# State-space phase of a fused block: taps, scaling and gating in place in PSUM, D as a constant diagonal, normalising on ScalarE, slots written out

**Trace summary.** The page is one execution under the profiler, slowest core; times in us unless marked ns, Lnnn a source line. Parts: engine busy times, 40 slices in busy tenths (PEclk is TensorE's granted clock), DMA queues, the critical chain, the costliest instruction groups (busy, mean ns, idle before and its releaser), DMA issues.

```text
span 979.7 us, 11766 instructions
## 1 busy us (share of the span) xinstructions
PE 831.3 (85%) x3576; PEld 665.1 (68%) x3576; DVE 625.3 (64%) x983; ACT 335.4 (34%) x577; POOL 475.6 (49%) x519
## 2 busy tenths in 40 slices
PE   0867976987797768698999899999899998999945
PEld 0645764766475646576888788888688886888834
DVE  6687999699789988355445664534745437543374
ACT  2244335424432553132334233333333332332200
POOL 6067647454655668032425554542745445444323
PEclk9976988898799877798999999999999999999977
DMA  6100020010001002493001010010100010000101
GB/s 237 44 1 1 14 73 12 33 65 21 21 21 65 22 22 76 143 365 126 12 1 43 3 63 23 22 33 32 64 16 27 11 54 31 13 11 23 54 0 43
DMA packets 29388, 47.51 MB, mean 48 GB/s; under 512 B 3104, under 2 KB 11296, under 8 KB 29344
## 3 DMA queue, kind: packets, MB, share of 16 engines
q1 hardware_dynamic: 29344, 46.97, 13.9%
HBM read 38.57 MB, written 8.39 MB: 48 GB/s over the span
## 4 chain that ended last, share of the span: by engine, by line
PE 47%; DVE 4%; SPq 3%; issue 2%; POOL 1%; DMA 1%; ACT 0%; POOLq 0%; DVEq 0%
PE p_u L1314 14%; PE p_m L1328 14%; PE p_g L1314 13%; PE p_f L1305 3%; SPq L1236 2%; SPq L1238 1%; DVE bn L1587 1%; DVE hr L1593 1%; DMA hz<-h_scratch 1%; PE p_f L1382 1%; PE p_x L1287 1%; PE p_x L1296 1%; POOL scl L1491 0%; POOL w_gu L1572 0%; DVE m L1695 0%
## 5 line engine op out<-in xcount | busy, mean ns | idle before, releaser
L1500 POOL TENSOR_TENSOR split_a<-w_gu,split_a 128x512 fp32r<-128x512 f32 x108 | 163.4, 1533 | 185.4 <-ACT split_a L1406 185.4
L1314 PE MATMUL p_g<-turned_hi,split_a 128*128 128x512 f32 (+1 forms) x448 | 153.9, 405 | 15.7 <-issue 9.7
L1314 PE MATMUL p_u<-turned_hi,split_a 128*128 128x512 f32 (+1 forms) x448 | 149.5, 395 | 6.3 <-DVE m L1695 6.3
L1695 DVE TENSOR_TENSOR m<-p_u,g 128x512 f32<-128x512 f32 x56 | 38.6, 690 | 147.9 <-PE p_u L1314 147.8
L1314 PEld LDWEIGHTS p_g<-turned_hi,split_a 128*128 128x128 f32 x448 | 85.8, 191 | 35.9 <-issue 11.9
L1444 ACT CAST m_hi<-m 128x512 fp32r<-128x512 f32 x56 | 34.8, 621 | 204.0 <-DVE m L1695 204.0
L1314 PEld LDWEIGHTS p_u<-turned_hi,split_a 128*128 128x128 f32 x448 | 85.2, 190 | 26.1 <-DVE m L1695 8.3
L341 PE MATMUL p_in<-turned_hi,split_a 128*128 128x512 f32 x160 | 69.6, 435 | 25.4 <-ACT raw L504 24.5
L1314 PE MATMUL p_g<-turned_lo,split_a 128*128 128x512 f32 (+1 forms) x224 | 88.7, 396 | 0.0
L1314 PE MATMUL p_u<-turned_lo,split_a 128*128 128x512 f32 (+1 forms) x224 | 88.2, 394 | 0.0
L1328 PE MATMUL p_m<-split_a,m_hi 128*128 128x512 f32 x224 | 87.3, 390 | 0.7 <-DVE split_b L1606 0.7
(11 more groups left out here) (244 smaller groups left out, 1831.9 us busy)
## 6 DMA issues: line engine op xcount, KB each, us to landing
xin<-x SPq DMA_DIRECT2D x8, 512.0 KB, 4.5
xr<-x SPq DMA_DIRECT2D x16, 256.0 KB, 2.6
h_scratch<-xr SPq DMA_DIRECT2D x16, 256.0 KB, 2.0
hr<-h_scratch SPq DMA_DIRECT2D x4, 1024.0 KB, 5.7
x<-x SPq DMA_DIRECT2D x8, 512.0 KB, 3.8
w_gu<-gate SPq DMA_DIRECT2D x7, 512.0 KB, 9.5
w_gu<-up SPq DMA_DIRECT2D x7, 512.0 KB, 10.2
w_dn<-down SPq DMA_DIRECT2D x7, 512.0 KB, 9.9
```

What stands on the lines that cost most here:

```text
L1314: ins = nc.tensor.matmul(bank[:, :], l[:, f % 2, k, which, :], zts(r, j, k * BT, BT), start=(n == 0), stop=(n == 3 * KD - 1))
L1500: ins = nc.gpsimd.tensor_tensor(gu_lo[:, f % 2, :, w, :], w_gu[:, :, w, cols], gu_hi[:, f % 2, :, w, :].bitcast(F32), ALU.subtract)
L1695: nc.vector.tensor_tensor(m32[:, :], p_u[:, :], g32[:, :], ALU.mult).then_inc(s["m_made"].sem, 1)
```

**Starting point.**

| what | value |
|---|---|
| time, median of 3 runs | 983.73 us (980.9 to 984.41) |
| span of the profiled execution | 979.7 us |
| profiled execution's own time | not given apart from its span |
| busy over the span | PE 831.3 us (85%), DVE 625.3 (64%), POOL 475.6 (49%), ACT 335.4 (34%) |
| state-space phase | about the first 410 us of the span |
| 410 to 980 us (MLP phase) | PE busy 528.23 of 570.00 us, granted clock 0.97 |

**Computes.**

```python
x = layernorm(x); h = rmsnorm(x) * ln1
z, xs, B, C, dt = split(h @ w_in.T)              # 512, 128, 128, 512, 4 columns
xs, B, C = silu(causal_conv4(xs|B|C) + conv_b)   # 4 taps per channel
dt = softplus(dt + dt_bias); cs = cumsum(dt * -exp(A_log))     # in chunks of 128 positions
att = (C B^T) * exp(cs_q - cs_k) (lower triangle) * dt
Y   = att @ xs + exp(cs) * (C @ S) + D * xs      # S: state carried over the chunks, 4 heads
S   = exp(cs_last) * S + (exp(cs_last - cs) * dt * xs)^T B
h   = x + (Y * silu(z)) @ w_out.T
# then rmsnorm, gate/up/down MLP (1792 wide), layernorms, linear + LoRA
```

**Patch.** Only the state-space phase is rewritten; its matrix products stay the same, but for the one with the state, which takes C itself in place of C scaled by exp(cs). In words:

- Convolution: ScalarE copies the projection to `raw` and makes the last tap and the bias in place in the PSUM bank; VectorE adds the three other taps, the first two in place in the bank, the third into `cx`. The bank is held until then.
- D: a constant diagonal `skip` is added to the scores by one operation, in place of four operations of 128 x 128.
- `C @ S` goes first into `p_y`, VectorE multiplies it by exp(cs) in place, and the product with the scores is added to it; GpSimd's scaling of C and both halves of the scaled C go.
- The decay stays in PSUM (`p_d`), and so does the gated output (`p_y`).
- The copy of xs and B goes, and the small product `wd` too.
- The normalising of the block after and of the residual go from VectorE to ScalarE.
- The loop goes: all 16 chunks are written out as slots, each with its share of the next block's projection, and each engine's order is new.

```diff
 # VectorE
-  tensor_scalar(acc, raw[:, n, :, 0:CW], cw_sb[:, n, 0:1], cb_sb[:, n:n+1], mult, add)
-  for k in range(1, TAPS):
-      scalar_tensor_tensor(out=acc, in0=raw[:, n, :, k:k+CW], scalar=cw_sb[:, n, k:k+1], in1=acc, mult, add)
+  def tap(j, g, k):                          # k = 0, 1, 2; sums = the bank of the projection
+      out = sums if k < TAPS - 2 else cxs(j, n * BT, BT)
+      scalar_tensor_tensor(out=out, in0=raw[:, n, :, k:k+CW], scalar=cw_sb[:, n, k:k+1], in1=sums, mult, add)
-  tensor_copy(xb32, cxs(i, 0, 2 * BT)[...])
-  tensor_tensor(wd, dec[:, :, P-1], dtv[...], mult)
-  tensor_tensor(att32, dec, mdt, mult)
-  tensor_tensor(att32, p_s, att32, mult)
-  for h in range(HEADS):
-      scalar_tensor_tensor(out=att32[:, h], in0=ident, scalar=head_sb[:, 1, h:h+1], in1=att32[:, h], mult, add)
+  tensor_tensor(mix, p_d, mdt, mult)
+  tensor_tensor(p_s, p_s, mix, mult)
+  tensor_tensor(att32, p_s, skip, add)
+  tensor_tensor(p_y, p_y, ecs[:, q % 2], mult)              # the state's part, before the scores' part
-  tensor_tensor(y32, p_y, z, mult);  tensor_tensor(y_lo, y32, y_hi, subtract)
+  tensor_tensor(p_y, p_y, z, mult);  tensor_tensor(y_lo, p_y, y_hi, subtract)
-  tensor_scalar(xin[:, u], xin[:, u], lz..., mult, add)     # normalising, 4 a block
-  tensor_scalar(xr[:, u], xr[:, u], keep..., mult, add)     # residual, 1 a chunk
 # ScalarE
+  activation(xin[:, u], xin[:, u], Identity, bias=lz..., scale=lz...)
+  activation(xr[:, u], xr[:, u], Identity, bias=keep..., scale=keep...)
   copy(raw[:, n, :, TAPS-1:], bank(g))
+  activation(bank(g), bank(g), Identity, bias=cb_sb[:, n:n+1], scale=cw_sb[:, n, TAPS-1:TAPS])
-  activation(dec, p_d, Exp)
+  activation(p_d, p_d, Exp)
-  copy(cp_hi, cp32)
 # GpSimd
-  tensor_tensor(cp32, c_of(i, u), ecs, mult)
-  tensor_tensor(cp_lo, cp32, cp_hi, subtract)
 # TensorE
   def project(j, g):
-      wait in_out(j, g - 1)
+      wait tap(j, 3 * (g - 2))  where 3 <= g < 9, else as before
+  def slot(i, q):                            # j = i + 1
+      if q == 0: turn(j, 0)
+      cumulate(i, q); turn_xb(i, q); scores(i, q)
+      if q == 0: turn(j, 1)
+      from_state(i, q); between(i, q)
+      if q == 0: turn(j, 2); turn(j, 3)
+      elif more: project(j, 3 * q - 1)
+      output(*prior(i, q))
+      if more: project(j, 3 * q)
+      if more and q == 3: project(j, 10)
+      new_state(i, q); within(i, q)
+      if more and q == 0: turn_dt(j)
+      if more and q < 3: project(j, 3 * q + 1)
-  with nc.tensor.Fori(1, BLOCKS - 1) as i: body(i, False, True)      # as on every engine
+  for i, q in CHUNKS: slot(i, q)
```

More of the change, by code:

```diff
@@ L211, in cxs, with bank, xb_of @@
+        def bank(g):
+            return p_in[(g + 1) % 2]
         def cxs(i, first, count):
-            return cx[:, bass.ds((i % 2) * CX + first, count)]
+            return cx[:, (i % 2) * CX + first:(i % 2) * CX + first + count]
+        def xb_of(i, n, u):
+            return cxs(i, n * BT + u * P, P)
         def c_of(i, u):
@@ L230, in flat, with prior, following @@
             return v.rearrange("p h q -> p (h q)")
+        def prior(i, q):
+            return (i, q - 1) if q else (i - 1, TILES - 1)
+        def following(i, q):
+            return (i, q + 1) if q + 1 < TILES else (i + 1, 0)
         x_blocks = x.rearrange("(b i c p) d -> b i p c d", b=BATCH, i=BLOCKS, c=CPB)
+        FIRST, FINAL = (0, 0), (BLOCKS - 1, TILES - 1)
+        CHUNKS = [(i, q) for i in range(BLOCKS) for q in range(TILES)]
         @block.sync
@@ L268, in _ @@
                 load_xr(0, u)
[L270 to L273, removed]
-                else:
[L276 to L283, removed]
+            sp.wait_ge(s["zt_ps"].sem, s["zt_ps"].at(0))
+            load_x(1)
+            for i in range(BLOCKS):
+                sp.wait_ge(s["zt_ps"].sem, s["zt_ps"].at(i + 1))
+                if i + 2 < BLOCKS:
+                    load_x(i + 2)
+                elif i + 2 == BLOCKS:
+                    sp.dma_start(xin[:, :, :], h_scratch[0:TILES].rearrange("u p d -> p u d")).then_inc(x_in.sem, 16)
+                else:
                     for n, w in enumerate((gate, up)):
@@ L287, in body @@
                     sp.dma_start(ln2_first[:, :], ln2).then_inc(first_w_in.sem, 16)
[L288 to L295, removed]
+                for q in range(TILES):
+                    store_h(i, q)
+                    if i + 1 < BLOCKS:
+                        sp.wait_ge(h_out.sem, h_out.at(i, 16 * (q + 1)))
+                        load_xr(i + 1, ORDER[q])
             sp.wait_ge(h_out.sem, h_out.at(BLOCKS - 1))
@@ L320, in project @@
[L320 to L344, removed]
@@ new lines, in turn @@
+            def turn(j, u):
+                t.wait_ge(s["normed"].sem, s["normed"].at(j, u + 1))
+                if u == 0:
+                    t.wait_ge(s["in_out"].sem, s["in_out"].at(j - 1, NG - 1))
+                elif u == 1:
+                    t.wait_ge(s["in_out"].sem, s["in_out"].at(j - 1))
+                else:
+                    t.wait_ge(s["zt_lo_made"].sem, s["zt_lo_made"].at(j, u - 1))
+                for k in range(KD):
+                    ins = nc.tensor.transpose(turn_banks[u][:, k * P:(k + 1) * P], xin[:, u, k * P:(k + 1) * P], ident[:, :])
+                ins.then_inc(s["zt_ps"].sem, 1)
@@ new lines, in project @@
+            def project(j, g):
+                kind, col, _ = IN_GROUPS[g]
+                if g == 0:
+                    t.wait_ge(s["zt_lo_made"].sem, s["zt_lo_made"].at(j))
+                elif g == 2:
+                    t.wait_ge(s["dt_abs"].sem, s["dt_abs"].at(j))
+                elif 3 <= g < 3 + CONV:
+                    t.wait_ge(s["tap"].sem, s["tap"].at(j, (TAPS - 1) * (g - 2)))
+                elif g >= 3 + CONV:
+                    t.wait_ge(s["in_out"].sem, s["in_out"].at(j, g - 1))
+                n = 0
+                if kind == "dt":
+                    for z in (zt_hi, zt_lo):
+                        for k in range(KD):
+                            ins = nc.tensor.matmul(bank(g)[0:2 * HEADS, :], wdt[:, k, :], z[:, k, :],
+                                                   start=(n == 0), stop=(n == 2 * KD - 1))
+                            n += 1
+                else:
+                    for k in range(KD):
+                        for l, r in split_passes(wi_hi, wi_lo, zt_hi, zt_lo):
+                            ins = nc.tensor.matmul(bank(g)[:, :], l[:, k, col:col + P], r[:, k, :],
+                                                   start=(n == 0), stop=(n == 3 * KD - 1))
+                            n += 1
+                ins.then_inc(s["in_ps"].sem, 1)
@@ L391, in back, with scores @@
-            def back(i, q):
+            def scores(i, q):
+                t.wait_ge(s["c_hi_made"].sem, s["c_hi_made"].at(i, q + 1))
+                t.wait_ge(s["c_lo_made"].sem, s["c_lo_made"].at(i, q + 1))
+                t.wait_ge(s["b_hi_made"].sem, s["b_hi_made"].at(i, q + 1))
+                t.wait_ge(s["b_lo_made"].sem, s["b_lo_made"].at(i, q + 1))
+                t.wait_ge(s["att_made"].sem, s["att_made"].at(i, q))
+                for n, (l, r) in enumerate(split_passes(b_hi, b_lo, c_hi, c_lo)):
+                    ins = nc.tensor.matmul(p_s[:, :], l[:, :], flat(r[:, :, :]), start=(n == 0), stop=(n == 2))
+                ins.then_inc(s["sc_ps"].sem, 1)
@@ new lines, in from_state @@
+            def from_state(i, q):
+                t.wait_ge(s["s_hi_made"].sem, s["s_hi_made"].at(i, q + 1))
+                t.wait_ge(s["s_lo_made"].sem, s["s_lo_made"].at(i, q + 1))
+                t.wait_ge(s["y_lo_made"].sem, s["y_lo_made"].at(i, q))
+                for h in range(HEADS):
+                    for n, (l, r) in enumerate(split_passes(s_hi, s_lo, c_hi, c_lo)):
+                        ins = nc.tensor.matmul(p_y[:, h * P:(h + 1) * P], l[:, q % 2, h, :], r[:, h, :],
+                                               start=(h == 0 and n == 0), stop=False, skip_group_check=True)
+                ins.then_inc(s["yo_ps"].sem, 1)
@@ L426, in output @@
                 ins.then_inc(s["o_ps"].sem, 1)
-            def body(i, first, more):
-                if not first:
-                    front(i - 1, 3)
-                    back(i - 1, 2)
-                    project(i, IN_AT[3])
-                    output(i - 1, 2)
-                project(i, IN_AT[0][:1])
-                if not first:
-                    back(i, -1)
-                front(i, 0)
-                project(i, IN_AT[0][1:])
-                turn(i + 1)
-                if not first:
-                    output(i, -1)
-                if more:
-                    project(i + 1, IN_AT[1][:1])
-                else:
-                    t.wait_ge(s["zt_lo_made"].sem, s["zt_lo_made"].at(i + 1))
-                front(i, 1)
-                if more:
-                    turn_dt(i + 1)
-                back(i, 0)
-                if more:
-                    project(i + 1, IN_AT[1][1:])
-                    output(i, 0)
```

(262 more changed lines are left out.)

542 lines of the change are left out of this document (178 added, 364 removed).

**Predicted.** VectorE was taken to bound the state-space phase, with TensorE next. About 45 us off the stretch from 100 to 400 us and 8 off the first 100 made 983.7 - 53, about 930 us, range 890 to 965.

**Effect.** The edit saved 4.7% of the run time.

The kernel after the change takes 937.43 us (median of 4 runs, 932.67 to 939.79), the kernel before 983.36 us (median of 4 runs). The ratio is 0.9531, with a 95% interval of 0.9501 to 0.9562: 4.7% faster. The span of the profiled execution went from 979.7 to 937.0 us.

The account below looks back on a forecast made before the run.

Parts of the forecast that it names:

- VectorE sets the pace before: State-space phase, 100 to 400 us: VectorE, busy 263.74 of 300 us, sets the pace; TensorE is busy 239.76.
- About 97 us of work less on VectorE, 80 of it in the stretch of 300 us: VectorE, state-space phase: 101 us removed, 22 added, 18 back from taps; near 185 us busy from 100 to 400 us.
- ScalarE has room: State-space phase: ScalarE, busy 122.79 us from 100 to 400 us, can take over about 60 operations.
- TensorE is the next bound; the stretch of 300 us falls by 45 us, to 255: From 100 to 400 us: TensorE bounds next, 240 us at this clock, about 206 at full; stretch about 255, 45 shorter.
- The first 100 us fall by 8 us: Start of the kernel: about 8 us shorter, since the first block's convolution stands alone on VectorE there.
- Banks held through three taps as the way to a slower kernel: Chunk chains: held banks and ScalarE's longer fixed list exceed 19 us a chunk; at 20, about 1000 us; slower 0.08.
- The MLP phase does not change: MLP phase, after the state-space phase: its time should not change.

**Why the prediction came out right, and which of its steps missed.**

The forecast was 930 us (890 to 965), faster; 937.43 us was measured. The main cause is the one named: VectorE's work between the first and the last chunk's scores fell from 274.8 to 174.4 us, and that stretch from 318.1 to 260.4 us. Half of this is shown: with the taps, D, the normalising and the residual put back on VectorE in the new order, VectorE was busy 52.6 us more there, TensorE waited 19.6 us more for two of its results, the stretch grew again by 29.1 of the 57.7 us, and the kernel took 963.65 us. The other half (the state's part scaled behind its product, the copies and halves that went, the results kept in PSUM, the order of the slots) was not taken apart; a rival there, untested, is GpSimd, whose work in the stretch fell from 195.1 to 136.6 us. The new order alone is not seen to bring the gain: that kernel with the work put back, VectorE busy for 581.1 us, spanned 962.2 us, and the kernel before, with normalising moved to ScalarE and one addition for the diagonal, VectorE busy for 580.2 us, spanned 957.9 us. Between the scores the new order was 11 us the shorter of these two, and ahead of them 10 us the longer.

- **VectorE sets the pace before.** The direction held, but not as a rate. Moving only the normalising to ScalarE in the kernel before took 25 us of work from VectorE in the stretch and 2.5 us from the stretch, and the kernel took 975.68 us; VectorE then stood 22.6 us waiting for the turned halves. One addition in place of the four operations for the diagonal, on the chain of each chunk, took another 13.8 us of work and 15.1 us of time, but 9.9 of these were TensorE's busy time at a higher clock (0.90 for 0.85) and 5.2 its idle time.
- **About 97 us of work less on VectorE, 80 of it in the stretch of 300 us.** It was 110.4 us up to the last scores (323.6 to 213.2) and 100.4 between the scores. The diagonal, the residual and the first taps went as said. The normalising was 28.4 us and not 23.4, as the last block's four operations (5.0 us) were not counted. The taps were mis-sized: 751 and 740 ns through the bank, not 690, so 14.6 us back (68.5 less 53.9) and not 18 (the forecast's own 72 x 261 ns is 18.8). Left out of the sum were the copy of xs and B (11.8 us before), the small product `wd` (3.9) and the low half of the gated output (14.4 to 11.1).
- **ScalarE has room.** It had: 139.96 of 260.40 us busy. Its new operations took 756 to 816 ns, against some 590 ns for its copies. The Trainium skill's page "ScalarE: Activation LUTs" (What ACT_TABLE_LOAD costs) gives 186 ns + 0.833 ns an element and 93 ns for each pointer operand; for 512 elements and two pointers that makes an estimate of 799 ns, and the trace agrees with a median of 800 ns for the normalising.
- **TensorE is the next bound; the stretch of 300 us falls by 45 us, to 255.** The stretch between the scores fell by 57.7 of 318.1 us, which is 54 in 300. TensorE is busy 88% of it, where I had reckoned with its present clock and some stalls; the granted clock rose from 0.84 to 0.92 as its idle time halved, and 23.6 of the 57.7 us are less busy time at the same work. The amount of idle time does not settle the clock: the kernel before with normalising moved and one addition for the diagonal was granted 0.90 at 60.5 us of idle time in 300.5, and the kernel before 0.84 at 64.8 in 318.1. That TensorE and its clock are now the bound is argued from the 88%, not shown: with D left out as well, the stretch shrank by only 2.6 us, but VectorE was relieved by only 2.3 us, as another of its operations then took longer. TensorE's largest waits that are left in it, most of them for VectorE, from the view of waits of after (78 to 338 us):

```profile
PE p_y L360 <- DVE y_lo L923: 9.7, 3, 3.8
PE p_d L325 <- POOL r_lo L703: 5.2, 5, 1.9
PE p_in L304 <- DVE turned_lo L791: 3.6, 3, 3.1
PE p_in L310 <- DVE cx L802: 2.9, 3, 1.8
```

- **The first 100 us fall by 8 us.** This step failed: the first scores come 11.1 us later (78.1 for 67.0 us). Block 0's convolution is indeed shorter on VectorE (22.8 us before the first scores, 13.6 after), but a projection now waits until the taps have left its bank, and in block 0 projections follow on each other with nothing between. With the taps back in SBUF and the bank free at the copy, the first scores come 6.6 us earlier. The other 4.5 us were not taken apart. The order of the first slot is the likely place: all of z and the SiLU of the whole block stand ahead of the first chunk, and TensorE has nothing to do for 11.2 us up to 76.05 us, where it waits for the normalising of block 1. Normalising block 1 earlier did not move the first scores, since the SiLU then came later.
- **Banks held through three taps as the way to a slower kernel.** It is true of block 0 alone. In the stretch of the chunks, TensorE waits 2.9 us in all for taps, as each slot has other work for it between two projections. The figures of this rival were off, too: it gave a chunk 19 us now and 20 us in the slower kernel, but from the first to the last scores are 15 chunks, so 21.2 us each before (318.1 / 15), and 17.4 after; 20 us would have been quicker than before.
- **The MLP phase does not change.** Its instructions don't, yet it took 574.2 in place of 571.0 us in the two profiled executions. VectorE, ScalarE and GpSimd are as busy as before to 0.1 us, and the granted clock over 380 us of it was 0.98 in place of 1.00. Why is open, and whether other executions show it, too. First before, then after:

```profile
528.70:908.70 380.00, 369.44 (x1655) 303.64 (x1654) 197.08 (x293) 123.74 (x220) 185.93 (x204) 1.00 0.09 30
```

```profile
482.80:862.80 380.00, 370.84 (x1646) 305.42 (x1645) 196.15 (x292) 122.42 (x218) 185.68 (x203) 0.98 0.09 30
```

So the total came near partly by luck, by errors against each other: the start was 19 us worse than forecast, the stretch between the scores 13 us better than the 45 us, and the MLP took 3.2 us.

**What to carry to other kernels.**

An engine that is 88% busy with a fixed order of work is worth relieving, but the gain is read from where the work stands: work taken away can come back as a wait elsewhere (25 us of the normalising for 2.5 us), or as longer times of other operations on the same engine (10.3 us of D taken away relieved VectorE by 2.3 us). Look, too, at the granted clock on both sides: with 34.1 us less idle time of TensorE it rose from 0.84 to 0.92, and the shorter busy time was two fifths of the gain in the stretch. A bank worked on in place is cheap where TensorE has other work between two uses, and dear where it has none (6.6 us in the first block).

**What the runs showed of the hardware that was not expected.**

- The same operation on VectorE took 338 to 1374 ns with all operands in SBUF beside a busy GpSimd, and 336 to 350 ns with one operand in PSUM. Busy time of VectorE thus seems to be partly waiting. A copy of 128 x 36 that takes 188 ns elsewhere took 4144 ns beside one GpSimd subtraction of 128 x 2048:

```profile
55.87 4.60 POOL L766 TENSOR_TENSOR turned_lo<-zs,turned_hi 128x2048 fp32r<-128x2048 f32 x1 [13.68 <-ACT turned_hi L609]
56.38 4.14 DVE L807 COPY raw<-raw 128x36 f32<-128x36 f32 x1
```

- The MLP phase, whose instructions are the same, took 570.4 us in the profiled execution with D left out and 574.2 us in that of the kernel after; over 380 us of it the granted clock was 0.99 in the one and 0.98 in the other.
